# First group of a two-block kernel: the gating of the hit columns one unit later, and GpSimd's split of the output weights behind the fifth unit

**Trace summary.** The page is one execution under the profiler, slowest core; times in us unless marked ns, Lnnn a source line. Parts: engine busy times, 40 slices in busy tenths (PEclk is TensorE's granted clock), DMA queues, the critical chain, the costliest instruction groups (busy, mean ns, idle before and its releaser), DMA issues.

```text
span 1825.3 us, 29073 instructions
## 1 busy us (share of the span) xinstructions
PE 1796.4 (98%) x8863; PEld 1501.9 (82%) x8863; DVE 1276.6 (70%) x3040; ACT 1117.4 (61%) x2616; POOL 441.9 (24%) x429
## 2 busy tenths in 40 slices
PE   6999999999999999999999999999999999999999
PEld 3667788888888888888888888888888878888887
DVE  6897777877767677767677677777776886544543
ACT  6656766666667676666666676666666664342331
POOL 3134504132323314041512123140303132011000
PEclk9999999999999999999999999999999999999999
DMA  9027567767586777687676867676777867313110
GB/s 348 6 87 245 176 191 211 204 199 216 166 233 180 206 205 201 187 251 214 210 228 180 234 185 219 198 214 190 216 211 204 235 180 270 102 47 115 35 34 24
DMA packets 239368, 331.25 MB, mean 181 GB/s; under 512 B 26008, under 2 KB 165528, under 8 KB 238880
## 3 DMA queue, kind: packets, MB, share of 16 engines
q1 hardware_dynamic: 238736, 328.93, 60.7%
q10 hardware_dynamic: 528, 1.05, 0.1%
HBM read 200.39 MB, written 129.50 MB: 181 GB/s over the span
## 4 chain that ended last, share of the span: by engine, by line
PE 92%; DVE 3%; ACT 2%; DMA 1%; issue 1%; SPq 0%; POOL 0%; DVEq 0%; ACTq 0%; POOLq 0%
PE ps L2083 27%; PE ps L2149 19%; PE ps L2275 11%; PE ps L2131 11%; PE ps L2116 10%; PE ps L2257 5%; PE ps L1257 2%; PE ps L2135 2%; PE ps L2113 1%; PE ps L120 1%; PE ps L1165 1%; DMA wm<-in_L_wmod_dram 1%; PE ps L1224 1%; DVE pt L2654 1%; ACT probs L2384 0%
## 5 line engine op out<-in xcount | busy, mean ns | idle before, releaser
L2083 PE MATMUL ps<-hA,wq 128*128 128x512 f32 x1536 | 385.8, 400 | 0.4 <-DVE qT L2605 0.4
L2149 PE MATMUL ps<-wo,oT 128*128 128x512 f32 x1536 | 366.5, 389 | 1.5 <-issue 0.8
L2630 DVE CUSTOM_DVE_ANT_0 ps<-ps,mask 128x512 f32<-128x512 f32 (+3 forms) x512 | 235.8, 523 | 150.0 <-PE ps L2116 149.0
L2149 PEld LDWEIGHTS ps<-wo,oT 128*128 128x128 f32 x1536 | 288.1, 188 | 62.0 <-issue 1.4
L2403 ACT ACTIVATE pt<-pd 128x1280 fp32r<-128x1280 f32 x128 | 163.0, 1274 | 280.6 <-PE ps L2131 253.0
L2083 PEld LDWEIGHTS ps<-hA,wq 128*128 128x128 f32 x1536 | 279.0, 188 | 56.9 <-issue 0.7
L2384 ACT ACTIVATE probs<-ps,nmax 128x512 f32<-128x512 f32 (+3 forms) x512 | 262.7, 531 | 65.1 <-DVE nmax L2630 65.0
L2392 ACT ACTIVATE probs<-probs,rinv 128x512 f32<-128x512 f32 (+3 forms) x512 | 246.2, 552 | 43.2 <-DVE rinv L2636 43.2
L2131 PE MATMUL ps<-pt,V 128*128 128x512 f32 (+2 forms) x1152 | 251.2, 347 | 3.1 <-DVE oT L2660 2.3
L2116 PE MATMUL ps<-kT,qT 128*128 128x512 f32 (+2 forms) x1152 | 223.7, 339 | 0.0
L2131 PEld LDWEIGHTS ps<-pt,V 128*128 128x128 f32 x1152 | 195.1, 189 | 31.2 <-issue 3.5
(11 more groups left out here) (263 smaller groups left out, 2549.8 us busy)
## 6 DMA issues: line engine op xcount, KB each, us to landing
turned_blocks<-tp SPq DMA_DIRECT2D x128, 640.0 KB, 3.4
pd<-turned_blocks SPq DMA_DIRECT2D x512, 160.0 KB, 3.5
wq_next<-in_L_attn_w_q_dram SPq DMA_DIRECT2D x16, 1024.0 KB, 6.9
wo_in<-in_L_attn_w_o_dram SPq DMA_DIRECT2D x15, 1024.0 KB, 9.5
turned_weights<-hf_chunk SPq DMA_DIRECT2D x168, 64.0 KB, 2.8
wm<-in_L_wmod_dram SPq DMA_DIRECT2D x4, 2048.0 KB, 15.8
turned_values<-tv SPq DMA_DIRECT2D x32, 256.0 KB, 4.0
xh_m<-turned_weights SPq DMA_DIRECT2D x28, 256.0 KB, 3.6
```

The lines of the kernel that those rows point to most:

```text
L2083: last = nc.tensor.matmul(ps[:, bank, :], w[i][:, c, cols], hT[k][:, c, b * S:(b + 1) * S], start=(c == 0 and n == 0), stop=(c == DC - 1 a ...
L2149: last = nc.tensor.matmul(ps[:, bank, :], oT[x_][:, b, h, r * P:(r + 1) * P], wo[y_][:, h, :], start=(h == 0 and n == 0), stop=(h == GQ - ...
L2630: nc.vector.tensor_tensor_reduce(out=v, in0=v, in1=mask[:, TB * P - KEYS[i]:], scale=-1.0, scalar=3e38, op0=ALU.add, op1=ALU.min, accum_ou ...
```

**Starting point.**

| | value |
|---|---|
| time, median of 3 runs | 1829.9 us (1829.4 to 1835.2) |
| time of the profiled execution | 1827.04 us |
| its span in the trace | 1825.3 us |
| TensorE busy (PE) | 1796.4 us, 98% |
| TensorE weight loads (PEld) | 1501.9 us, 82% |
| VectorE busy (DVE) | 1276.6 us, 70% |
| ScalarE busy (ACT) | 1117.4 us, 61% |
| GpSimd busy (POOL) | 441.9 us, 24% |
| share of TensorE in the chain of work that ended last | 92% |
| granted TensorE clock, mean | 0.996 |

**Computes.**

```python
# block 0: x (4, 512, 512)
x = x + ga * L0_attention(h)                         # one key/value head of 16
h = layernorm(x) * (1 + cb) + sb
dots = softmax(h @ centroids.T / 0.1)                # 64 clusters
hits = dots > 0.01
query_sel   = any(hits, axis=1)                      # rows that are computed
row_sel     = any(hits, axis=0)[assignments]         # output columns: the "hit columns"
x = x + gb * where(query_sel & row_sel, h @ weight.T + bias, 0)
# block 1: causal attention, 32 query heads of 128, 8 key/value heads, then a gated FFN
h = layernorm(x) * (1 + ca) + sa
q, k, v = h @ w_q, h @ w_k, h @ w_v                  # 4096, 1024, 1024 wide
probs = softmax(causal(q @ k.T * 128**-0.5))
x = x + ga * ((probs @ v) @ w_o)
...                                                  # gated FFN, 1792 wide
```

**Modification.** VectorE calls `hit_gates` after the fourth unit's work instead of after the third's. GpSimd waits, ahead of the first group's four `out_row` splits, until VectorE has turned the probabilities of the fifth unit (`t_done` counts one for each unit).

```diff
@@ GpSimd, body of a group
                             if at_group(g, 0):

                                 pool.wait_ge(spilled, SPILLS)
+
+                                pool.wait_ge(t_done, 5)
                             for h in range(GQ):
                                 out_row(h)
@@ VectorE, body of a group, end of unit u
                                 if turns and u in (1, 5):
                                     turn_rows(g, u // 4)
-                                if first and u == 2:
+                                if first and u == 3:
                                     hit_gates(dve)
                                 if at_group(g, FIRST_T) and u == 3:
                                     late_mods(dve)
```

**Effect.** The kernel needs nearly the same time, 0.17% less.

| | before | after |
|---|---|---|
| median, 12 runs each | 1830.94 us | 1827.03 us |
| lowest to highest | 1829.4 to 1835.2 us | 1825.59 to 1829.95 us |
| profiled execution, its span | 1827.04 us, 1825.3 us | 1828.0 us, 1826.3 us |

The ratio is 0.9983, 95% interval 0.9975 to 0.9990: 3.1 us less (1.8 to 4.6); the medians themselves lie 3.9 us apart. A second set of the changed kernel against other runs of before gave 1826.90 against 1830.47 us, ratio 0.9984 (0.9975 to 0.9994). The two profiled executions cannot be compared by their spans: that of before, 1827.04 us, is 3.9 us under the median of its kernel, that of after 1.0 us above it, and the span of after is the longer. What has to be compared is the stretch that the change touches.

The account below looks back on a forecast made before the run. TensorE was taken to bound the kernel, busy 98% of the span; closing its gap gives 1829.9 - 1.4 = 1828.5 us, with nothing from the later splits, range 1826.3 to 1831.0 us.

Parts of the forecast that it names:

- Where the gap came from: TensorE's 1.41 us gap before the second unit's attention output: 1.28 us gating precedes VectorE's low half; moving it closes the gap.
- Where the gating lands: On VectorE behind the fourth unit: the 1.28 us gating should fit the idle 1.85 us waiting for the value projection.
- The sum: 1829.9 - 1.4 = 1828.5 us: Whole kernel: closing TensorE's gap saves about 1.4 us, under 0.1%, as TensorE runs back to back behind it.
- This half should cost nothing and bring nothing: GpSimd's delayed output-weight splits: last ends near 219, TensorE needs the rows about 223.9, some 5 us left; no effect.
- the splits' collisions with VectorE: Delayed GpSimd splits slowed to 20.5 us, output projection waits about 6.5 us, 1835 us; slower by over 0.3% given 0.03.

**Why the prediction was right in time and short by half in the gain.**

**Main cause.** The change makes the kernel 3.1 us faster (ratio 0.9983, 0.9975 to 0.9990) since it takes a 1.4 us gap out of TensorE's work, and with it a fall of TensorE's granted clock that followed this gap in two of three traces, followed a longer gap of 3.35 us in a fourth, and stood in none of the five traces without a gap there. Up to the eighth unit of the first group, counted from the fourth unit's scores, the unchanged kernel took 37.96 us in one trace and 39.51 us in another; the changed one took 36.61 and 36.43 us. Of the 3.0 us between 39.51 and the mean of the last two, 1.55 us (39.51 - 37.96) are the clock and about 1.4 us the gap. The executions without a profile agree: over the whole execution the granted clock was 0.99460 in the mean of 73 of the unchanged kernel and 0.99535 in 23 of the changed one. By an estimate from these two, 0.00075 x 1828 = 1.4 us of clock went with the change on average, so that gap and clock make 2.8 us.

**Where the gap came from: right.** The prediction held that the gating, 1.28 us on VectorE ahead of a low half that TensorE waited for, made the gap, and that moving it would close the gap. It closed in every trace with the gating moved, and grew from 1.4 to 3.35 us with the gating done twice, at a ratio of 1.0011 (1.0002 to 1.0020). With the gating alone moved, the time was 1829.11 against 1830.47 us (ratio 0.9988, 0.9979 to 0.9997).

**Where the gating lands: right.** It was to fit into the idle time before the turn of the values. It did, and left 0.19 us of idle time.

**"The sum: 1829.9 - 1.4 = 1828.5 us": the term that was mis-sized.** The prediction priced the gap at its own length. Its basis was a trace in which the granted clock stayed at 1.00 behind the gap. In a second trace of the same kernel it fell to 0.50 (1.2 GHz) from 201 to 203 us, and the six matmuls of the attention output took 2.35 us instead of 1.49. By that trace the gap cost 1.4 + 1.55 = 2.95 us, and the measured 3.1 us is of that size. With six useless matmuls in the gap and nothing else changed, TensorE's output started just as late, the clock stayed at 1.00 in the one trace and the median was 1827.86 against 1830.47 us (ratio 0.9990, 0.9977 to 1.0002). This points to the idle gap as what brings the fall, but does not settle it: the time's interval reaches 1, and 3 of 12 executions had a mean clock of 0.994 or less, against 15 of 29 of the unchanged kernel beside them. Another fall, near 70 us, stands in eight of nine traces with TensorE busy 2.00 of the 2.00 us ahead of it, so a gap is not needed for one. The Trainium skill (TensorE: Matmul & The Clock Gate, What's actually happening) describes the same two levels, 1.2 GHz for an idle array and 2.4 GHz for a busy one; the rows agree, with 0.50 and 1.00. A fall in every execution would make 2.95 us, the mean clocks make 2.8; both lie in the interval of the gain, 1.8 to 4.6 us. The prediction took its price from the one trace in three that lacked the fall.

**"This half should cost nothing and bring nothing": right in cost, wrong in gain.** The new wait alone, with the gating left where it was, gave 1.0001. It cost nothing, for the last split ended at 219.76 us, 4.9 us before its use; foreseen were 219 and 5. But with the gating moved and the splits left early, VectorE's 128x1280 low half in the fifth unit took 2.01 and 2.05 us beside a GpSimd subtract, against 1.46 us behind the wait, and TensorE waited 0.75 and 0.79 us for it, against 0.19 and 0.36 us. That is 0.4 us on the way to the eighth unit (means of 36.88 and 36.52). The prediction had looked at the splits' collisions with VectorE only in their new place. It had not seen that the moved gating alone makes VectorE reach this low half while a subtract is under way; in the kernel before it began only 0.14 us before the subtract ended, and took 1.49 us. In the times the moved gating without the late splits stood at 1829.29 and 1829.11 us, the full change at 1827.03 and 1826.90: 2.3 and 2.2 us apart. The ratios' intervals overlap (0.9988 with 0.9979 to 0.9997 against 0.9984 with 0.9975 to 0.9994 in the set that they shared), but over all 22 and 23 executions the means, 1829.00 and 1827.48 us, lie 1.5 us apart (0.7 to 2.4, an estimate from their spread). So the late splits do bring something once the gating is moved. A clock that falls behind the 0.75 us wait is not the reason: the mean granted clock is 0.99536 without them and 0.99535 with them. What makes the rest above 0.4 us stays open.

The rule in the Trainium skill (SBUF — State Buffer, SBUF: two separate sides) is that a VectorE operation with two SBUF inputs and a GpSimd operation that reads SBUF lock a common pair of ports for the whole instruction, so that the later one is blocked. The rows agree: the low half, 1.46 us alone, began at 207.75 and took 2.01 us where a subtract ran until 208.41, and a GpSimd cast that began beside it took 1.88 us against 0.61 us alone.

**The time.** 1828.5 us were predicted, 1827.03 measured, within 1826.3 to 1831.0. That the two lie only 1.5 us apart is in part luck: the three runs known beforehand had a median of 1829.9 us, later sets of 12, 33 and 29 runs of the same kernel 1830.94, 1831.32 and 1830.47 us. From 1830.94 the same sum gives 1829.5 us, 2.5 us above what was measured.

**What to carry to other kernels.**

Price a gap of TensorE by what runs behind it too: look at the granted clock and at the same matmuls' durations after the gap, in more than one trace, since one of two traces of this very kernel hid the fall. Where the mean granted clock of every execution is on record, compare its means too: here they showed what single traces could not, 40 of 73 executions at 0.994 or less before and none of 23 after. When a small VectorE task is moved off TensorE's path, also see which VectorE operation with two SBUF inputs now meets a GpSimd one; a wait on GpSimd where 5 us were to spare cost nothing here (ratio 1.0001). For gains of 0.2%, the spans of two single profiled executions can even have the wrong sign, as here (1825.3 before, 1826.3 after).

**What the runs showed of the hardware.**

- An idle gap of 1.38 to 1.41 us in otherwise nearly gapless TensorE work was followed by over 3 us at a granted clock of 0.50 (1.55 us lost) in two of three traces, and not in the third; a gap of 3.35 us by a longer stretch. Gaps of 0.75 and 0.79 us in two traces were not followed by any fall, and neither was one of 1.56 us near 155 us, which stands in all nine traces. So the length of a gap alone does not tell whether a fall comes.
- The granted clock also fell to 0.50 near 70 us in eight of nine traces (0.60 over 70 to 72 us in the second trace of the kernel before), though TensorE had been busy 2.00 of the 2.00 us ahead of it. Between 40 and 55 us all nine traces have it too.
- VectorE's 128x1280 low half, an operation with two inputs in SBUF, took 1.46 to 1.49 us in the first group, but 2.01, 2.05 and 2.12 us in three traces where it began while a GpSimd subtract was under way. A GpSimd cast that began beside it took 1.87 or 1.88 us instead of 0.61.
- Without the change touching them, TensorE's steps behind the first group differ from trace to trace: a wait of 0.36 to 0.63 us for the low half of the probabilities near 815 to 821 us stands in five of nine traces, and one of 0.24 to 0.66 us near 1443 to 1446 us in four. These waits, and the falls that come in some executions only, may be part of why the runs of one kernel spread over 4 us and more; how large a part was not measured.
